# One slot list for all engines in an attention and routed-expert kernel: keys and queries alternate, 16 expert tiles start early

## The chip, the cores and the metric

The kernel runs on one core of one Trainium2 chip. The metric is the device time of one execution in microseconds. The core has five engines with instruction queues of their own, each served strictly in order: TensorE (PE, with its weight loads as PEld), VectorE (DVE), ScalarE (ACT), GpSimd (POOL) and SyncE (SP), which here only issues transfers. They are synchronised by semaphores that are written by hand.

## The reference

The input x has 4 batches of 1024 tokens with 256 features, 4096 tokens in all. Two layers follow, each with a residual and a layer norm:

```python
q = softmax((x @ Wq.T + bq) @ Wfq.T + bfq)      # over all 256 features
k = softmax((x @ Wk.T + bk) @ Wfk.T + bfk)
v = x @ Wv.T + bv
# 16 heads of 16 features
scores = q k^T                                   # per batch and head
probs = scores / sum(scores)                     # no softmax here
x = layernorm(x + probs @ v)

s = x @ sign(tile_sigs).T                        # 8 experts
e = argmax(s)
x = layernorm(x + x @ W[e] + b[e])               # one 256x256 expert per token
```

Because the attention weights are linear in k, probs @ v is q times a 16x16 matrix per head (the sum over tokens of k and v), divided by q times the sum of k. No 1024x1024 matrix is formed, but a batch's queries need the whole batch's keys. The routing needs a token's final first-layer value.

## The kernel before

Tokens are handled in 32 tiles of 128, eight to a batch (`BODY = 8`). Each engine's program is a sequence of loops, `pipelined(engine, turns, body)`, whose body is called for eight steps in each turn. In a step each engine works on tiles at different lags, which `tile_at` computes. The order of each engine's list is fixed by hand; nothing is planned at run time. There are three stages, one after another.

The key stage (functions `keys`, TensorE's from L875) runs over all 32 tiles. The folded weight Wk.T Wfk.T is computed once by `fold` and is split into a rounded high part and a remainder (L577, L579). VectorE splits each transposed token tile in the same way (L604, L606), and TensorE multiplies three of the four combinations, six matmuls (L885). VectorE adds the bias and takes the negated maximum (L595), ScalarE takes the exponential with its sum (L462), VectorE the reciprocal (L612), and ScalarE scales the token tile by it (L468). TensorE sums exp(k)^T x over the eight tiles of a batch in PSUM (L898), with one extra column for the sum of k. At the end of a batch this sum is copied, transposed by TensorE (L920), copied again and multiplied by Wv (L910), and VectorE spreads it over a head mask (L628 to L635). The result `kvd` is kept for four batches, and x is kept in SBUF for all tiles.

The query stage (functions `queries`, TensorE's from L962) runs over all 32 tiles again. SyncE loads the transposed tokens a second time. TensorE projects in plain fp32 (L870), VectorE takes the maximum (L720), ScalarE the exponential (L502). TensorE transposes it (L983), ScalarE copies (L494), TensorE multiplies by `kvd` (L974), VectorE divides by the denominators (L695, L708), adds x (L732) and takes the statistics (L690, L702). ScalarE normalises (L510) into an eight-slot buffer `x1`. GpSimd writes token numbers beside the rows in that buffer (L412), and may do so in a slot only when the slot's former scatter has landed. TensorE transposes the result (L944), ScalarE copies (L526), TensorE multiplies by the signs (L957). Every four tiles VectorE finds the best expert (`route`), TensorE counts ranks (L1002 to L1007), VectorE computes row numbers (`place`, L773), and GpSimd scatters the four tiles' rows to a DRAM buffer with one region per expert (L423). Between keys and queries VectorE adds the identity to the expert weights (L669), which serves the residual.

The expert stage begins when all tokens are scattered. VectorE computes a table of 40 row starts and experts (L788 to L810) from the final counts. SyncE and ScalarE store four padding blocks each behind the regions' ends (`store_pads`, L277). TensorE runs 13 matmuls without use for the result (`keep_warm`, L860). Then 39 expert tiles follow: SyncE loads a tile of rows (L368), TensorE transposes (L1028), ScalarE copies (L537), TensorE multiplies by the tile's expert (L1039), VectorE adds the bias and takes statistics (L822, L833), ScalarE normalises eight tiles later (L556), and GpSimd scatters the rows to the output by token number (L444).

Of the kernel before, what the change touches and what calls it, by code (L numbers as in the profile page):

```python
# [6 lines left out]
F32 = mybir.dt.float32  # L23
F32R = mybir.dt.float32r
BF16 = mybir.dt.bfloat16
# [5 lines left out]
P = 128  # L31
HEADS = 16
EPS = 1e-5
BODY = 8
GROUP = 4

Tile = namedtuple("Tile", "turn slot n least")


def tile_at(turn, turns, step, lag):  # L40


    d = step - lag
    assert -BODY <= d < BODY
    mine = turn if d >= 0 else turn - 1
    if isinstance(turn, int) and not 0 <= mine < turns:
        return None
    least_turn = mine if isinstance(turn, int) else (1 if d >= 0 else 0)
    slot = d % BODY
    return Tile(mine, slot, mine * BODY + slot, least_turn * BODY + slot)  # L50


def wait_tiles(engine, semaphore, tile, plus):

    if isinstance(tile.n, int) and tile.n + plus <= 0:
        return
    assert tile.least + plus >= 1 or isinstance(tile.n, int)
    engine.wait_ge(semaphore, tile.n + plus)


def wait_turns(engine, semaphore, tile, plus, each=1):

    if isinstance(tile.turn, int) and tile.turn + plus <= 0:
        return
    assert tile.least // BODY + plus >= 1 or isinstance(tile.n, int)
    engine.wait_ge(semaphore, (tile.turn + plus) * each)


def wait_groups(engine, semaphore, tile, plus, size=GROUP):

    n = tile.turn * (BODY // size) + tile.slot // size + plus
    if isinstance(n, int) and n <= 0:
        return
    assert tile.least // size + plus >= 1 or isinstance(tile.n, int)
    engine.wait_ge(semaphore, n)


def held(engine, turn, passed):


    if not isinstance(turn, int):
        engine.sem_inc(passed, 1)


def pipelined(engine, turns, body, after_first=None, drain=True):


    for step in range(BODY):
        body(0, step)
    if after_first:  # L90
        after_first()
    with engine.Fori(1, turns) as turn:
        for step in range(BODY):
            body(turn, step)
    for step in range(BODY if drain else 0):
        body(turns, step)


def build(nc, x, xT, Wq, Wk, WfqT, WfkT, WvT, bq, bk, bv, bfq, bfk, sigsT, W, b, out):
    N, E = x.shape  # L100
    X = W.shape[0]
    NT = N // P
    BATCHES = 4
    assert NT == BATCHES * BODY and E == 2 * P
# [6 lines left out]
    TILES_B = -(-((N + X * (P - 1)) // P) // BODY) * BODY  # L111
    TURNS_B = TILES_B // BODY
    EXPERT_TILES = (N + X * (P - 1)) // P
    GROUPS = BODY // GROUP
    MM_LAG = 2
    RING = 4
    NORM_LAG = 8
# [3 lines left out]
    with ExitStack() as ctx:  # L121
# [10 lines left out]
        x_sb = sb("x_sb", [P, NT, E])  # L132
# [3 lines left out]
        wqc = sb("wqc", [P, 2, E])  # L136
# [4 lines left out]
        kvd = sb("kvd", [P, BATCHES, 2, KVW])  # L141
        sign = sb("sign", [P, 2, X])
        ident = sb("ident", [P, P])
        head_mask = sb("head_mask", [P, HH])
        before = sb("before", [P, P], BF16)
        ones = sb("ones", [P, P], BF16)
        eps = sb("eps", [P, 1])
        falling = sb("falling", [P, GROUP, X])
        region_start = sb("region_start", [P, GROUP, X])
        token_id = sb("token_id", [P, NT], I32)  # L150

# [3 lines left out]
        bf_row = sb("bf_row", [P, 2, E])  # L155
        sigs = sb("sigs", [P, 2, X])
        sign_neg = sb("sign_neg", [P, 2, X])
        iota_i = sb("iota_i", [P, 2 * X], I32)

        xT_sb = sb("xT_sb", [P, 2, 2, GROUP * P])  # L160
        xTs = sb("xTs", [P, GROUP, 2, 2, P], F32R)
        neg_s = sb("neg_s", [P, 2, E])
        neg_max = sb("neg_max", [P, 2])
        e_sb = sb("e_sb", [P, GROUP, E])
        zsum = sb("zsum", [P, 2])
        xr = sb("xr", [P, GROUP, E + 1])
        g_sb = sb("g_sb", [P, 2, E + 1])
        gT_sb = sb("gT_sb", [P, 2, E])
        kv_tmp = sb("kv_tmp", [P, 2, P])
        eT_sb = sb("eT_sb", [P, 2, 2, P])  # L170
        rden = sb("rden", [P, 2, 2, HH])
        ctxn = sb("ctxn", [P, 2, E])
        y = sb("y", [P, BODY, E])
        stats = sb("stats", [P, BODY, 6])
        mv = sb("mv", [P, BODY, 2])
        lnv = sb("lnv", [P, BODY])
        rstd = sb("rstd", [P, BODY])
        nmr = sb("nmr", [P, BODY])
        x1 = sb("x1", [P, BODY, ROW])
        x1T = sb("x1T", [P, GROUP, 2, P])  # L180
        best = sb("best", [P, GROUP])
        is_best = sb("is_best", [P, GROUP, X])
        first = sb("first", [P, GROUP])
        onehot = sb("onehot", [P, 2, GROUP + 1, X], BF16)
        at_row = sb("at_row", [P, GROUP, X])
        row_of = sb("row_of", [P, 2, GROUP], I32)
# [4 lines left out]
        ones_x = sb("ones_x", [P, X])  # L191
        tile_end = sb("tile_end", [P, X])
        skip_rows = sb("skip_rows", [P, X])
        iota_j = sb("iota_j", [P, TILES_B], I32)
        j_f = sb("j_f", [P, TILES_B])
        past = sb("past", [P, TILES_B, X])
        skipped = sb("skipped", [P, TILES_B, X])
        off_f = sb("off_f", [P, TILES_B])
        exp_f = sb("exp_f", [P, TILES_B])
        row_tab = sb("row_tab", [P, TILES_B], I32)  # L200
        expert = sb("expert", [P, TURNS_B, BODY])
        packed = sb("packed", [P, TURNS_B, BODY])
        place_value = sb("place_value", [P, BODY])
        packed_f = sb("packed_f", [P, TURNS_B])
        expert_tab = sb("expert_tab", [P, TURNS_B], I32)
        pad_tab = sb("pad_tab", [P, X], I32)
        filler = sb("filler", [P, ROW])

        xs = sb("xs", [P, BODY, ROW])
        xs_id = sb("xs_id", [P, TILES_B], I32)  # L210
        xsT = sb("xsT", [P, RING, 2, P])
        o_sb = sb("o_sb", [P, BODY, E])

        assert X ** BODY <= 1 << 24

        bank = [ctx.enter_context(nc.psum_tensor(f"bank{i}", [P, 512], F32)) for i in range(8)]
        fold_ps, fold_row_ps = bank[2][:, :], bank[6][:, 0:E]
        proj_ps = [bank[0][:, 0:E], bank[1][:, 0:E]]
        g_ps = [bank[3][:, 0:E + 1], bank[4][:, 0:E + 1]]
        gT_ps = [bank[5][:, 0:E], bank[6][:, 0:E]]  # L220
        kv_ps = bank[7][:, 0:E].rearrange("p (h e) -> p h e", h=2)
        eT_ps = bank[2][:, 0:E].rearrange("p (c t) -> p c t", c=2)
        ctx_ps = [bank[3 + i][:, 0:2 * KVW].rearrange("p (h e) -> p h e", h=2) for i in range(2)]
        x1T_ps = bank[5][:, :].rearrange("p (t c n) -> p t c n", t=2, c=2)
        score_ps = bank[6][:, 0:GROUP * X].rearrange("p (t e) -> p t e", t=GROUP)
        rank_ps = bank[7][:, 0:GROUP * X].rearrange("p (t e) -> p t e", t=GROUP)
        f_ps = [bank[i][:, 0:E] for i in (0, 1, 6, 7)]
        xsT_ps = [bank[2 + i][:, 0:E].rearrange("p (c t) -> p c t", c=2) for i in range(RING)]
        count_ps = bank[7][:, 64:64 + X]

# [838 lines left out]
```

## Time and profile before

| what | value |
|---|---|
| median of 3 runs | 245.16 us (244.59 to 246.13) |
| profiled execution, its own time | 244.37 us |
| its span, first to last instruction | 242.6 us |
| mean granted TensorE clock | 0.910 of full speed |
| TensorE / VectorE / ScalarE / GpSimd busy | 82% / 65% / 55% / 31% |
| key stage | from 11 us to about 73 us |
| query stage | about 73 us to 164 us |
| counts, table, padding, last scatters | about 164 us to 175 us |
| expert stage | 175 us to the end |

The profile is of one execution. Times in it are microseconds from the first instruction. A group of instructions is named by its line in the kernel, the engine, the operation and the tiles that it writes and reads; "x32" is a number of instructions. An fp32 matmul appears as two instructions, one of the rounded kind as one. An arrow in brackets names what ended the idle time before an instruction.

### The profile page before, as it was taken

Reading aid. Unit: us, or ns where it says so; the run is one execution under the profiler, and the core shown is the slowest. Engines: PE = TensorE matmul, PEld = TensorE weight load, DVE = VectorE, ACT = ScalarE, POOL = GpSimd, SP = SyncE. Lnnn points to the kernel's source line nnn. Section 1 sums busy time; section 2 is a strip of 40 time slices with the busy share of each in tenths; the row PEclk is TensorE's granted clock in tenths of the full one; section 3 lists DMA queues with packets and bytes.
Section 4 is the critical chain, followed back from the end, with each engine's and each line's share of the span. In section 5 each row is a group of like instructions: output and inputs, shape, how many; then the busy total and the mean of one; then the engine's idle time right before and its main releaser. Section 6 shows DMA issues by size and latency. Waiting matters only on the chain.

```text
span 242.6 us, 5277 instructions
## 1 busy us (share of the span) xinstructions
PE 198.2 (82%) x1201; PEld 168.5 (69%) x1201; DVE 157.5 (65%) x667; ACT 132.3 (55%) x357; POOL 76.0 (31%) x118
## 2 busy tenths in 40 slices
PE   6599999999999887999999999570889999992000
PEld 1489989899888776999988897460368888871000
DVE  0586877877764789888987888518037887875000
ACT  2064565756653375777776777430036797877200
POOL 6000000000000000255164362564101777777770
PEclk9989999999999999999999999755599999998555
DMA  5965065443539502224233110214755686732210
GB/s 153 367 197 168 29 178 163 129 136 92 167 98 372 226 2 84 79 102 146 85 121 109 67 67 25 89 67 145 211 141 155 186 236 209 228 113 95 87 61 0
DMA packets 23395, 32.68 MB, mean 135 GB/s; under 512 B 3245, under 2 KB 17070, under 8 KB 23248
## 3 DMA queue, kind: packets, MB, share of 16 engines
q1 hardware_dynamic: 19056, 23.13, 31.2%
q0 software_dynamic: 3456, 8.66, 9.8%
q10 hardware_dynamic: 864, 0.67, 1.1%
q8 instruction: 7, 0.11, 0.2%
q14 instruction: 12, 0.10, 0.1%
HBM read 22.71 MB, written 10.65 MB: 138 GB/s over the span
## 4 chain that ended last, share of the span: by engine, by line
PE 49%; issue 11%; DVE 11%; POOL 9%; DMA 9%; ACT 5%; DVEq 1%; POOLq 1%; SPq 1%; ACTq 0%
PE bank L1039 13%; PE bank L898 7%; PE bank L870 6%; DMA routed_rows<-x,row_of 5%; PE bank L885 5%; POOL out L444 4%; POOL routed_rows L423 4%; PE bank L1028 4%; PE bank L957 3%; PE bank L944 3%; DMA xT_sb<-in_xT 3%; PE bank L974 3%; ACT e_sb L462 2%; PE bank L910 2%; ACT x L510 1%
## 5 line engine op out<-in xcount | busy, mean ns | idle before, releaser
L423 POOL DMA_INDIRECT routed_rows<-x,row_of x32 | 31.4, 981 | 123.3 <-DVE row_of L773 109.0
L444 POOL DMA_INDIRECT out<-o_sb,xs_id x39 | 37.9, 972 | 27.6 <-ACT o_sb L556 19.1
L1039 PE MATMUL bank<-w_sb,xsT 128*128 x156 | 40.2, 381 | 0.8 <-ACT xsT L537 0.7
L885 PE MATMUL bank<-wkc,xTs 128*128 128x256 f32 x192 | 33.5, 313 | 3.1 <-DVE wkc L579 2.4
L898 PE MATMUL bank<-xr,e_sb 128*128 128x257 f32 x128 | 32.9, 384 | 0.7 <-issue 0.7
L870 PE MATMUL bank<-wqc,xT_sb 128*128 128x256 f32 x128 | 32.9, 380 | 0.0
L885 PEld LDWEIGHTS bank<-wkc,xTs 128*128 128x128 f32 x192 | 27.4, 198 | 5.6 <-DVE wkc L579 2.8
L1039 PEld LDWEIGHTS bank<-w_sb,xsT 128*128 128x128 f32 x156 | 26.7, 190 | 3.5 <-issue 1.4
L462 ACT ACTIVATE e_sb<-neg_s,neg_max 128x256 f32<-128x256 f32 x32 | 16.3, 509 | 23.1 <-DVE neg_max L595 22.6
L822 DVE TENSOR_TENSOR y<-bank,bias_sb 128x256 f32<-128x256 f32 x39 | 16.5, 424 | 17.1 <-PE bank L1039 15.3
L502 ACT ACTIVATE e_sb<-neg_s,neg_max 128x256 f32<-128x256 f32 x32 | 16.3, 508 | 18.3 <-DVE neg_max L720 18.0
L556 ACT ACTIVATE o_sb<-y,nmr,rstd 128x256 f32<-128x256 f32 x39 | 23.3, 598 | 4.2 <-DMA out<-o_sb,xs_id 4.2
L898 PEld LDWEIGHTS bank<-xr,e_sb 128*128 128x128 f32 x128 | 22.2, 189 | 3.7 <-ACT xr L468 1.2
L537 ACT COPY xsT<-bank 128x256 f32<-128x256 f32 x39 | 14.1, 361 | 18.9 <-PE bank L1028 18.8
L870 PEld LDWEIGHTS bank<-wqc,xT_sb 128*128 128x128 f32 x128 | 22.0, 190 | 1.7
L468 ACT ACTIVATE xr<-x_sb,xr 128x256 f32 (+1 forms) x32 | 16.4, 512 | 10.6 <-DVE xr L612 10.6
L974 PE MATMUL bank<-kvd,eT_sb 128*128 (+1 forms) x128 | 21.7, 292 | 0.1
L957 PEld LDWEIGHTS bank<-sign,x1T 128*128 128x128 f32 x128 | 18.1, 209 | 2.9 <-ACT x1T L526 2.1
L510 ACT ACTIVATE x<-y,nmr,rstd 128x256 f32<-128x256 f32 x32 | 17.3, 588 | 4.4 <-POOL x L412 4.1
L957 PE MATMUL bank<-sign,x1T 128*128 128x8 f32 x128 | 17.3, 262 | 1.4 <-ACT x1T L526 1.4
L974 PEld LDWEIGHTS bank<-kvd,eT_sb 128*128 128x128 f32 x128 | 17.8, 190 | 0.7 <-issue 0.2
L595 DVE CUSTOM_DVE_ANT_0 neg_s<-bank,bk_row 128x256 f32<-128x256 f32 x32 | 13.6, 424 | 7.0 <-PE bank L885 3.9
(117 smaller groups left out, 320.5 us busy)
## 6 DMA issues: line engine op xcount, KB each, us to landing
xT_sb<-in_xT SPq DMA_DIRECT2D x16, 512.0 KB, 3.7
xs<-routed_rows SPq DMA_DIRECT2D x39, 132.0 KB, 2.2
x_sb<-in_x SPq DMA_DIRECT2D x8, 512.0 KB, 3.6
w_sb<-in_W SPq DMA_DIRECT2D x2, 1024.0 KB, 8.3
bias_sb<-in_b SPq DMA_DIRECT2D x1, 1024.0 KB, 11.7
out<-o_sb,xs_id POOLq DMA_INDIRECT x39, 2.4
routed_rows<-filler ACTq DMA_DIRECT2D x4, 132.0 KB
routed_rows<-filler SPq DMA_DIRECT2D x4, 132.0 KB
```

What stands on the lines that cost most here:

```text
L423: pool.indirect_dma_start(out=rows, out_offset=bass.IndirectOffsetOnAxis(ap=row_of[:, group, i:i + 1], axis=0), in_=x1[:, slot, :], in_off ...
L444: pool.indirect_dma_start(out=out, out_offset=bass.IndirectOffsetOnAxis(ap=xs_id[:, n:n + 1], axis=0), in_=o_sb[:, n % BODY, :], in_offset ...
L462: act.activation(e_sb[:, t.slot % GROUP, :], neg_s[:, par, :], ACT.Exp, scale=-1.0, bias=neg_max[:, par:par + 1], accum_out=zsum[:, par:pa ...
L510: act.activation(x1[:, t.slot, 0:E], y[:, t.slot, :], ACT.Identity, scale=rstd[:, t.slot:t.slot + 1], bias=nmr[:, t.slot:t.slot + 1]).then ...
L556: act.activation(o_sb[:, slot, :], y[:, slot, :], ACT.Identity, scale=rstd[:, slot:slot + 1], bias=nmr[:, slot:slot + 1]).then_inc(f_norme ...
L822: dve.tensor_tensor(y[:, n % BODY, :], f_ps[n % RING], bias_sb[:, expert_columns(packed_experts, n)], ALU.add).then_inc(f_biased, 1)
L870: last = pe.matmul(proj_ps[t.slot % 2], xT_sb[:, t.slot // GROUP, c, (t.slot % GROUP) * P:(t.slot % GROUP + 1) * P], weights[:, c, :], sta ...
L885: last = pe.matmul(proj_ps[par], xTs[:, t.slot % GROUP, xi, c, :], wkc[:, wi, c, :], start=(xi + wi + c == 0), stop=((xi, c) == (1, 1)))
L898: last = pe.matmul(g_ps[h], e_sb[:, t.slot % GROUP, h * P:(h + 1) * P], xr[:, t.slot % GROUP, :], start=(t.slot == 0), stop=(t.slot == BOD ...
L957: last = pe.matmul(score_ps[:, i, :], x1T[:, i, c, :], sign[:, c, :], start=(c == 0), stop=(c == 1))
L974: last = pe.matmul(ctx_ps[par][:, h, :], eT_sb[:, par, h, :], one(kvd[:, bass.ds(t.turn, 1), h, :]), start=True, stop=True)
L1039: last = pe.matmul(f_ps[r], xsT[:, r, c, :], w_sb[:, c, expert_columns(packed_experts, n)], start=(c == 0), stop=(c == 1))
```

## The change

The three stages become one list of slots, numbered 0 to 135, which all engines walk through in the same order. In each slot an engine does what functions of the slot number give it. Nothing is looped at run time; the programs are unrolled.

- Key tile t stands in slot t up to t = 8, then in every even slot (2t - 8). Query tile t stands in the odd slot 2t + 9. So keys and queries alternate from slot 9 to 54, and the last nine query tiles stand alone in every second slot up to 71.
- The transposed tokens are loaded and split once; eleven split tiles are kept for the queries (`xTs`), and x has 16 slots instead of 32. The query projection uses the split form with six matmuls, as the key projection does.
- The key product is made the other way round: ScalarE scales exp(k) instead of x, and TensorE computes x^T k, which is the transposed sum directly. The four transposes and two copies at a batch's end go. The sum of k is made by GpSimd, one addition per tile (`sum_keys`), and two thin matmuls.
- Two query tiles share one division, one addition of x and one reciprocal on VectorE. The tokens' numbers are written to `x1` once at the start, and `x1` has a slot for each of the 32 tiles. The identity is added to the expert weights by GpSimd.
- The routing table is made three times, after 16, 24 and 32 tiles. The first two tables give eight full expert tiles each, run at every second slot from 64 to 94. The other 23 follow one per slot from slot 98.
- All eight padding blocks are stored by SyncE. The 13 matmuls before the expert tiles go.
- Expert tiles use three PSUM banks in turn for the late tiles and one for the early, instead of four.

The diff, cut to its core (the three slot loops are GpSimd's, ScalarE's and TensorE's):

```diff
+def key_slot(t):
+    return t if t <= BATCH else 2 * t - BATCH
+def query_slot(t):
+    return 2 * t + BATCH + 1
+def pair_slot(p):
+    return query_slot(2 * p + 1)
+def kv_slot(b):
+    return key_slot(BATCH * b + BATCH - 1) + 4
+def g_slot(t):
+    b = t // BATCH
+    return max(key_slot(t) + 2, kv_slot(b - 1) + 2 if b else 0)
+GROUP_SIZES = [8, 4, 4, 4, 4, 4, 4]
+CUTS = [16, 24, 32]
+ROW_TILES = [8, 8, 23]
+EARLY_SLOT = 64
+LATE_SLOT = 98
+SLOTS = 136
+def c_slot(n):
+    return EARLY_SLOT + 2 * n if n < EARLY else LATE_SLOT + n - EARLY
+def norm_slot(n):
+    return c_slot(n) + (11 if n < EARLY else 8)
...
-            with sp.Fori(1, BATCHES) as batch:
-                for half in range(2):
-                    sp.wait_ge(q_ready, (batch - 1) * BODY + (half + 1) * GROUP)
-                    load_xT(batch, half)
-            store_pads(sp, 0)
+            for k, (first_n, count) in enumerate(zip(PHASE_FIRST, ROW_TILES)):
+                last = k == len(CUTS) - 1
+                if last:
+                    sp.wait_ge(pads_ready, 1)
+                    for e in range(X):
+                        end = sp.value_load(pad_tab[0:1, e:e + 1], min_val=0, max_val=FILL)
+                        sp.dma_start(rows[bass.ds(end, P), :], filler[:, :]).then_inc(pads_stored, 16)
+                sp.wait_ge(row_tab_ready, k + 1)
...
+            for S in range(SLOTS):
+                for t in keys.get(S - 2, ()):
+                    sum_keys(t)
+                if S in (33, 35):
+                    expert_weights((S - 33) // 2)
+                for t in scatters.get(S, ()):
+                    scatter_x1(t)
+                for n in norms_c.get(S, ()):
+                    scatter_out(n)
...
+            for S in range(SLOTS):
+                for t in queries.get(S - 2, ()):
+                    save_eT(t)
+                for t in keys.get(S - 1, ()):
+                    scale_keys(t)
+                for p in pairs.get(S - 7, ()):
+                    deviations(p)
+                for p in pairs.get(S - 10, ()):
+                    save_x1T(p)
+                for b in kvs.get(S + 1, ()):
+                    save_gT(b)
+                for p in pairs.get(S - 8, ()):
+                    normalise(2 * p)
+                    normalise(2 * p + 1)
+                if S in FRONT_AT:
+                    exponents(*FRONT_AT[S])
...
+            def project(i, kind, t):
+                weights = wkc if kind == "k" else wqc
...
+                for xi, wi in ((0, 0), (0, 1), (1, 0)):
+                    for c in range(2):
+                        last = pe.matmul(proj_ps[FRONTS[i][0] % 2], xTs[:, t % XT_RING, xi, c, :],
+                                         weights[:, wi, c, :], start=(xi + wi + c == 0), stop=((xi, c) == (1, 1)))
...
+            def key_products(t):
...
+                for c in range(2):
+                    last = pe.matmul(gT_ps[:, c, :], x_sb[:, t % X_RING, c * P:(c + 1) * P], ekn[:, t % E_RING, :],
+                                     start=(k == 0 and c == 0), stop=(k == BATCH - 1), skip_group_check=True)
...
-            keep_warm(13)
+            for S in range(SLOTS):
+                if S in FRONT_AT:
+                    project(*FRONT_AT[S])
+                for t in gs.get(S, ()):
+                    key_products(t)
+                for t in queries.get(S - 2, ()):
+                    query_transposes(t)
+                for t in queries.get(S - 3, ()):
+                    contexts(t)
+                for p in pairs.get(S - 9, ()):
+                    token_transposes(p)
+                for p in pairs.get(S - 11, ()):
+                    scores(p)
+                for b in kvs.get(S, ()):
+                    key_values(b)
+                for g in groups.get(S - 13, ()):
+                    ranks(g)
+                if S - 15 in cut_at:
+                    counts(cut_at[S - 15])
+                if S == 3:
+                    fold(1, wq_loaded)
+                for n in tiles_c.get(S, ()):
...
+                    expert_transposes(n)
+                for n in tiles_c.get(S - 2, ()):
...
+                    expert_products(n, word)
```

VectorE's list has, per slot, in this order: `shifts` of the pair seven slots back, the reciprocal of the key tile one slot back, the mask step of a batch, the denominators and the division of the pair four slots back, the maximum of this slot's tile, the addition of x (five back), the statistics (six back) and the split of the key tile two slots ahead; the routing and table steps are put between these one at a time, and the table after the last tile in one piece.

## Rows read from the trace of the kernel before

**Rows 1.** The page, part 1: busy us, share, instructions.

```profile
PE 198.2 (82%) x1201; PEld 168.5 (69%) x1201; DVE 157.5 (65%) x667; ACT 132.3 (55%) x357; POOL 76.0 (31%) x118
```

**Rows 2.** Windows by stage: length, busy PE, PEld, DVE, ACT, POOL; clock; DMA.

```profile
31.00:61.00 30.00, 29.18 (x184) 26.43 (x184) 23.54 (x97) 18.42 (x53) 0.00 (x0) 1.00 0.45 139
99.00:117.60 18.60, 18.55 (x140) 17.06 (x138) 16.32 (x80) 14.01 (x37) 8.63 (x12) 1.00 0.34 115
170.00:175.00 5.00, 4.56 (x11) 1.64 (x12) 0.34 (x2) 0.00 (x0) 0.95 (x1) 0.50 0.65 197
175.00:182.00 7.00, 6.19 (x33) 4.54 (x32) 1.94 (x5) 2.33 (x7) 0.00 (x0) 1.00 0.60 158
```

**Rows 3.** Timeline: start, us, engine, line; first and ninth key tile.

```profile
11.38 3.94 PE L885 MATMUL bank<-wkc,xTs 128*128 128x256 f32 x18 [2.41 <-DVE wkc L579]
...
26.73 1.06 PE L885 MATMUL bank<-wkc,xTs 128*128 128x256 f32 x6
```

**Rows 4.** Chain of waits: start, us, what; key and query phases.

```profile
66.29 0.89 PE bank L910 x8
...
68.75 0.70 PE bank L885 x6
...
69.45 0.87 PE bank L898 x4
...
99.31 0.87 PE bank L870 x4
...
101.94 0.79 PE bank L957 x8
...
117.99 0.86 PE bank L870 x4
```

**Rows 5.** Groups by line: busy us, mean ns, idle before and releaser.

```profile
L494 ACT COPY eT_sb<-bank 128x256 f32<-128x256 f32 x32 | 11.8, 369 | 6.2 <-PE bank L983 5.6
...
L468 ACT ACTIVATE xr<-x_sb,xr 128x256 f32 (+1 forms) x32 | 16.4, 512 | 10.6 <-DVE xr L612 10.6
...
L822 DVE TENSOR_TENSOR y<-bank,bias_sb 128x256 f32<-128x256 f32 x39 | 16.5, 424 | 17.1 <-PE bank L1039 15.3 <-issue 0.5 <-ACT o_sb L556 0.4
...
L833 DVE BATCH_NORM_STATS2 stats<-y 128x6 f32<-128x256 f32 x39 | 16.2, 418 | 0.0
...
L669 DVE TENSOR_TENSOR w_sb<-w_sb,ident 128x1024 f32<-128x1024 f32 x2 | 2.4, 1214 | 0.0
```

**Rows 6.** Timeline, between the last query tiles and the expert tiles.

```profile
155.71 1.09 ACT L510 ACTIVATE x<-y,nmr,rstd 128x256 f32<-128x256 f32 x2 [2.69 <-POOL x L412]
...
161.71 1.88 PE L957 MATMUL bank<-sign,x1T 128*128 128x8 f32 x8 [0.68 <-ACT x1T L526]
```

**Rows 7.** Timeline of SyncE's queue, padding stores and expert loads.

```profile
166.88 3.91 SPq L277 DMA_DIRECT2D routed_rows<-filler  x4
...
173.26 38.06 SPq L368 DMA_DIRECT2D xs<-routed_rows  x39
```

**Rows 8.** Chain of waits, last projection, last scatter, two expert products.

```profile
147.57 0.86 PE bank L870 x4
...
169.98 3.05 DMA routed_rows<-x,row_of
...
203.85 0.87 PE bank L1039 x4
...
204.93 0.87 PE bank L1039 x4
```

**Rows 9.** Timeline of TensorE just ahead of the expert tiles.

```profile
170.44 5.20 PE L860 MATMUL bank<-ones 128*128 128x512 bf16 x13 [4.74 <-DVE expert_tab L810]
...
175.47 1.44 PE L1028 MATMUL bank<-ident,xs 128*128 128x128 f32 x6
```

**Rows 10.** Timeline of GpSimd, first and last of 39 output scatters.

```profile
186.96 0.97 POOL L444 DMA_INDIRECT out<-o_sb,xs_id  x1 [16.01 <-ACT o_sb L556]
...
235.46 0.97 POOL L444 DMA_INDIRECT out<-o_sb,xs_id  x1 [0.30 <-issue]
```

More of the change, by code:

```diff
@@ L17 @@
-from collections import namedtuple
 from contextlib import ExitStack
@@ L33 @@
 EPS = 1e-5
[L34 to L58, printed above, removed]
@@ L61, in wait_turns @@
[L61 to L75, printed above, removed]
@@ L78, in held @@
[L78 to L96, printed above, removed]
+BATCH = 8
+CHUNK = 4
+def key_slot(t):
+    return t if t <= BATCH else 2 * t - BATCH
@@ L99, in build, with at @@
+def norm_slot(n):
+    return c_slot(n) + (11 if n < EARLY else 8)
+def at(slot_of, count, lag=0):
+    out = {}
+    for i in range(count):
+        out.setdefault(slot_of(i) + lag, []).append(i)
+    return out
 def build(nc, x, xT, Wq, Wk, WfqT, WfkT, WvT, bq, bk, bv, bfq, bfk, sigsT, W, b, out):
@@ L190, in build @@
         tiles_f = sb("tiles_f", [P, X])
[L191 removed]
+        taken = sb("taken", [P, X])
+        avail = sb("avail", [P, X])
         tile_end = sb("tile_end", [P, X])
[L193 to L199, printed above, removed]
@@ L373, in _ @@
+            for slot in range(Y_RING):
+                sp.wait_ge(out_stored[slot], 16 * len(range(slot, EXPERT_TILES, Y_RING)))
         @block.gpsimd
@@ new lines, in place, with step, stepped @@
+                dve.wait_ge(at_row_ready, g + 1)
+                with nc.allow_low_precision(reason="row numbers are whole"):
+                    dve.tensor_reduce(row_of[:, GROUP_FIRST[g]:GROUP_FIRST[g] + size], at_row[:, 0:size, :],
+                                      AX, ALU.add).then_inc(row_ready, 1)
+            table_steps = [0]
+            def step(instruction):
+                table_steps[0] += 1
+                instruction.then_inc(table_step, 1)
+            def stepped():
+                dve.wait_ge(table_step, table_steps[0])
@@ new lines, in expert_products @@
+            def expert_products(n, word):
+                pe.wait_ge(xsT_saved, n + 1)
+                m = last_in_bank(f_bank, n)
+                if m is not None:
+                    pe.wait_ge(f_biased, m + 1)
+                elif f_bank(n) < 2:
+                    pe.wait_ge(neg_ready, LAST_FRONT_OF_BANK[f_bank(n)] + 1)
+                else:
+                    pe.wait_ge(ctxn_ready, PAIRS)
+                for c in range(2):
+                    last = pe.matmul(f_ps(n), xsT[:, n % 4, c, :], w_sb[:, c, expert_columns(word, n)],
+                                     start=(c == 0), stop=(c == 1))
+                last.then_inc(f_ready, 1)
```

1362 lines of the change are left out of this document (690 added, 672 removed).

## The prediction

> **What bounds the kernel now.** I began with the shares of busy time [rows 1]: TensorE is busy 82% of the span, but a share over the whole span mixes stages, so the windows by stage come next [rows 2]. Over 16 key tiles (31 to 61 us) TensorE is busy 29.18 of 30.00 us, over 8 query tiles (99 to 117.6) 18.55 of 18.60, with VectorE at 78% and 88%. Both loops are bound by TensorE, with VectorE next. Between 170 and 175 us TensorE only warms up, at a granted clock of 0.50, then it runs at 1.00. The timeline and the chain of waits give the pitches. The first key product starts at 11.38 us, the ninth at 26.73 [rows 3]. A key tile costs a split projection of 0.70 us and a product of 0.87; a query projection costs 0.87 and each batch's key-value product 0.89 [rows 4]. The projections of nine successive query tiles start at 99.31 to 117.99 us: 18.68/8 = 2.34 us a tile.
>
> After the loops no resource is full. The groups by line give the prices of single steps [rows 5]. ScalarE waits 2.69 us for GpSimd, which must see a slot's scatter land before it writes the next ids, and the last scores take 1.88 us [rows 6], against 0.79 at full clock [rows 4]. Then four padding stores on SyncE (3.91 us, four more on ScalarE beside them) precede the expert loads, from 173.26 us [rows 7]. The last projection ends at 147.57 + 0.86 = 148.4; the last row scatter lands at 169.98 + 3.05 = 173.0; expert products follow every 1.08 us [rows 8]. First expert transposes: 175.5 [rows 9]. From there the limit is not TensorE: 39 output scatters on GpSimd start from 186.96 to 235.46, so (235.46 - 186.96)/38 = 1.276 us each [rows 10], and the 242.6 us end follows.
>
> **The change, part by part.** The sum is made against the profiled execution: span 242.6, its time 244.4 (1.8 around it), median of the runs 245.16, or 0.8 above that.
>
> Start, slots 0 to 8 (nine key tiles, second fold): the same work in the same order, so slot 9 starts at 26.73 + 1.57 = 28.3 us. Added constants on GpSimd end well before 8 us, under the weight loads: nothing.
>
> Slots 9 to 54 (23 pairs of a key and a query slot). TensorE: query tile 2.34 - 0.87 + 0.70 = 2.17, because the split projection is priced as the key one [rows 4]; key tile 0.70 + 0.87 = 1.57; together 3.74. The direct product costs what the old one did and drops the transposes. New is a wait. In an odd slot ScalarE first copies eT, whose transposes TensorE issues only in that slot, and only then scales the keys that the next slot's key product needs. Between those transposes and that product TensorE has one projection (0.70) as cover, ScalarE needs 0.37 + 0.51 [rows 5]. The stall is at least 0.18 (no hand-over time) and at most 0.88 (no cover); I take 0.45, nearer the lower end, for two hand-overs. That gives 4.19, say 4.2. VectorE check: 23.54/16 + 16.32/8 = 3.51 busy per pair [rows 2]; at 88% busy that is 4.0, just under. 23 x 4.2 = 96.6. Less some 3 for the first pairs, which have no scores or contexts yet; plus three key-value steps at 0.89 + 0.40 (two thin products, by the score row: 0.79 for four) = 3.9; plus 1.5 for the first contexts, one slot behind the first key-value product. Slot 55 starts at 28.3 + 99.0 = 127.3. The 2 x 1.21 us that VectorE spent on the expert weights [rows 5] move to GpSimd, idle in that stretch.
>
> Slots 55 to 63 (4.5 query tiles): 2.4 each (2.17, and 2.04/0.88 = 2.3 for VectorE) is 10.8, the fourth key-value step 1.3, the last key product 0.9, and the first table's 19 small VectorE instructions some 1.5: 14.5. Slot 64 at 141.8. The last scatters of tile 15 stand in slot 57 and the table ends near slot 62, so the first expert rows (table, then load) are just in time; taken as no stall.
>
> Slots 64 to 71 (3.5 query tiles, each with an expert tile): TensorE 2.17 + 1.08 = 3.25; VectorE 2.04 + 0.42 + 0.42 + small = 3.0, at 88% 3.4. 3.5 x 3.4 = 11.9; last projection ends at 154.4, six later than before.
>
> The stretch to the late experts: before 175.5 - 148.4 = 27.1. Removed: the wait on ids (own x1 slots; 2.69 for one pair, of which 1.5 lies on the last pair's chain, as ScalarE's logarithm queues behind it), and half-clock work, 1.88 - 0.79 for the scores plus the transposes, 1.3 in all, if the early experts keep TensorE busy. Added: all eight padding stores are on SyncE, 3.9 more [rows 7]; before, their landing and the last row scatter's were level at 173, so all 3.9 shows. Added too: eight early expert tiles stand in the in-order queues of three engines among the steps of the last pair; between nothing and 8 x 1.08 = 8.7; I take 2, as TensorE otherwise idles there. What is queued behind: if tile 8's rows are late in slot 80, scores in slot 82 and all after wait for them. Sum 27.1 - 1.5 - 1.3 + 3.9 + 2 = 30.2: late transposes at 184.6.
>
> The end: before 242.6 - 175.5 = 67.1. 16 tiles fewer in the scatter queue: 16 x 1.276 = 20.4 less. The warm-up is gone: TensorE warmed for some 4.6 us at half clock [rows 9], so about two late tiles run at 2.17 instead of 1.08, +2.2. 48.9.
>
> Span 184.6 + 48.9 = 233.5; with 1.8 and 0.8, **236 us**.
>
> GpSimd gains 28 additions of 128x256 and two of 128x1024. No row shows such an addition there. By the nearest row, VectorE's, it costs 0.42 [rows 5], by GpSimd's slowest instruction 0.97; beside 1.28 per scatter either fits in a 4.2 us pair, so nothing on the path, if it blocks nobody. The Trainium skill (SBUF — State Buffer, "Who interferes with whom") says that a VectorE instruction with two SBUF inputs and a GpSimd one that reads SBUF exclude each other; (GPSIMD Engine Reference, "Performance versus the Vector engine") gives 4.5 us for an addition of 2048 columns, hence an estimate of 0.56 for 256. By that rule up to 0.56 a pair would be added to VectorE's 3.51. No run here shows it yet: in 99 to 117.6 GpSimd only makes descriptors.
>
> **The rivals.** *A, better overlap (0.17)*: ScalarE runs ahead and the pair takes TensorE's 3.74 (for: TensorE was 99.7% busy over query tiles; against: the order of ScalarE's list). 23 x 0.46 = 10.6 less, and 1.5 in the mixed slots: 224. *B, the gain is eaten behind slot 64 (0.17)*: tables, scatters and loads come late for tiles 0 and 8, and the last pair's chain pays for the early experts. For: three in-order engines behind one wait. Price: 2 to 3 at tile 0 and the upper bound of the queueing, 8.7 - 2: 9, 245. *C, VectorE becomes the bound, slower than before (0.16)*: in each pair it must serve both a splitting key tile and a query tile, with GpSimd's addition holding it up. At the 78% it reached in the key loop 3.51 is 4.50, plus one blocked instruction of 0.42: 4.92. 23 x 0.72 = 16.6 more: 253. It decides from 236 + 23 x 0.51, that is a pair of 4.7 us. *D*: that the split projection is no cheaper is hardly possible, since the same six products stand in the key loop.
>
> **How the numbers follow.** Forecast 0.50, its own range 229 to 242 (pair 3.95 to 4.4). About 1% (2.5 us) is what a measurement of this kernel can tell from no change. Faster: 0.50 + 0.17 + 0.03 of B = 0.70; within 1%: 0.14 of B; slower: 0.16. The range 224 to 247 takes in A's centre and B, leaves out C and A's lower tail.
>
> **What would show it.** Per pair: key products of successive even slots 4.2 us apart, with a gap of 0.3 to 0.6 ahead of the key product put down to ScalarE's scaling (A: none; C: VectorE over 90% busy, its two-input instructions longer than 0.43). The split query projection at 0.70. Slot 64's transposes at 142 without a wait on the load. No idle on ids. SyncE's padding row x8 near 7.8 us. The first late tiles at half clock. The last 23 scatters 1.28 us apart. The forecast falls if the pair is over 4.7, or if the last projection is later than 160 us or the late experts begin more than 35 us after it.

## The result and the profile after

The changed kernel takes 253.14 us (median of 4 runs, 252.27 to 254.07), the kernel before beside it 245.27. The ratio is 1.032, 95% interval 1.027 to 1.037. The forecast was 236 us, faster than before: wrong in sign and in size. The profiled execution took 254.07 us with a span of 252.3, where the sum of the forecast had 233.5.

The page of the changed kernel, its shares of busy time and its granted clock by fortieths of the span:

```profile
PE 200.9 (80%) x1253; PEld 172.6 (68%) x1253; DVE 158.6 (63%) x628; ACT 128.7 (51%) x353; POOL 100.6 (40%) x133
...
PEclk9589999999999999999999999995976559999655
```

TensorE's share is 80% against 82% [rows 1]; the span grew by 10 us. GpSimd has 25 us more work. The granted clock falls from about 170 us on and is back at full from about 208 us.

A table by stage shows where the forecast failed. The stages are cut at events that the timeline of the changed kernel shows; "forecast" is the working of the prediction. The prediction has 30.2 us for the stretch from the last projection to the late transposes as a whole. It is split here afterwards, by the kernel before, whose padding table (its timeline) stands 17.3 us after its last projection:

```profile
165.73 0.17 DVE L788 TENSOR_TENSOR pad_tab<-bank,region_start 128x8 int32<-128x8 f32 x1
```

So 17.3 - 1.5 - 1.3 + 2 = 16.5 us are forecast up to the table, and 13.7 behind it.

| stretch | forecast us | measured us | difference |
|---|---|---|---|
| start to first key product | 11.4 | 13.4 | +2.0 |
| to the first query projection (slot 9) | 16.9 | 17.3 | +0.4 |
| slots 9 to 54, keys and queries paired | 99.0 | 96.3 | -2.7 |
| slot 55 to the end of the last projection | 27.1 | 31.8 | +4.7 |
| to the padding table | 16.5 | 29.3 | +12.8 |
| to the first late transposes | 13.7 | 16.6 | +2.9 |
| to the end | 48.9 | 47.6 | -1.3 |
| sum | 233.5 | 252.3 | +18.8 |

The start varies by itself: in twelve profiles, two of this kernel and ten of variants, the first key product lies between 10.8 and 13.4 us. TensorE's first product of weights, which waits for them to land, starts between 5.9 and 8.1 us there. The paired slots went nearly as forecast. Two thirds of the miss lie between the last projection and the padding table.

**The paired slots.** The chain of waits of the changed kernel, ScalarE's key scaling (L533) and TensorE's key product (L999); columns are start, duration, what:

```profile
111.93 0.52 ACT ekn L533
112.49 1.13 PE bank L999 x4
...
115.76 0.52 ACT ekn L533
116.42 1.10 PE bank L999 x4
...
120.11 0.52 ACT ekn L533
120.67 1.13 PE bank L999 x4
```

Key products follow 3.9 and 4.3 us apart, and each starts just when the scaling ends. The 23 pairs took 96.3 us, 4.19 each with all extras; the forecast had 99.0, or 4.30 each with its extras, and 4.2 without them. So the wait was there as forecast, and the extras were priced some 3 us too high.

**GpSimd beside VectorE.** The timeline around the additions of the identity to the expert weights (L469):

```profile
77.62 2.82 POOL L469 TENSOR_TENSOR w_sb<-w_sb,ident 128x1024 f32<-128x1024 f32 x1
...
78.14 2.45 DVE L661 CAST xTs<-xT_sb 128x256 fp32r<-128x256 f32 x1
...
81.11 0.98 PE L983 MATMUL bank<-wkc,xTs 128*128 128x256 f32 x6 [1.30 <-DVE xTs L663]
...
82.50 2.37 POOL L469 TENSOR_TENSOR w_sb<-w_sb,ident 128x1024 f32<-128x1024 f32 x1
...
83.00 1.88 DVE L733 SCALAR_TENSOR_TENSOR nmr<-mv,rstd 128x2 f32<-128x2 f32 x1 [0.60 <-ACT rstd L540]
...
85.15 0.28 DVE L661 CAST xTs<-xT_sb 128x256 fp32r<-128x256 f32 x1
```

A cast (L661) that takes 0.28 us at 85.15 takes 2.45 at 78.14, and a product of two columns (L733) 1.88, each from its own start until GpSimd's addition has ended. TensorE then waits 1.30 us for the split.

**From the last projection to the padding table.** TensorE's timeline:

```profile
158.02 1.07 PE L983 MATMUL bank<-wqc,xTs 128*128 128x256 f32 x6
...
178.03 0.95 PE L1058 MATMUL bank<-sign,x1T 128*128 128x8 f32 x8
...
184.84 0.19 PE L1082 MATMUL bank<-onehot,ones 128*128 128x8 f16 x1 [1.01 <-DVE onehot L766]
...
193.07 2.07 PE L1110 MATMUL bank<-w_sb,xsT 128*128 x4 [3.13 <-DVE yc L861]
...
204.66 0.64 PE L1097 MATMUL bank<-ident,xs 128*128 128x128 f32 x2
```

The last projection starts at 158.02 us, the last scores at 178.03, the counts at 184.84; so 20.0 us from projection to scores, where the kernel before took 161.71 - 147.57 = 14.1 us [rows 6, 8]. VectorE's timeline in the same stretch:

```profile
180.61 0.42 DVE L861 TENSOR_TENSOR yc<-bank,bias_sb 128x256 f32<-128x256 f32 x1 [0.94 <-PE bank L1110]
...
181.02 0.18 DVE L740 TENSOR_REDUCE best<-bank 128x4 f32<-128x32 f32 x1
...
187.73 0.42 DVE L861 TENSOR_TENSOR yc<-bank,bias_sb 128x256 f32<-128x256 f32 x1 [2.52 <-PE bank L1110]
188.07 0.16 DVE L792 CAST pad_tab<-bank 128x8 int32<-128x8 f32 x1
...
192.19 0.41 DVE L861 TENSOR_TENSOR yc<-bank,bias_sb 128x256 f32<-128x256 f32 x1
```

The scores of the last pair end at 178.98, yet VectorE looks for the best expert (L740) only at 181.02. Ahead of it in its list stands the bias of an early expert tile (L861), which waits for TensorE's product. The counts are done at 185.0 us, but the padding table (L792) is written at 188.07, again right behind such a bias, which had kept VectorE waiting 2.52 us. TensorE in turn stands still for 3.13 us before the product at 193.07, since VectorE makes the whole table (188.07 to about 191.9 us) before it serves the bias at 192.19.

SyncE's queue, padding and late loads:

```profile
189.05 8.11 SPq L412 DMA_DIRECT2D routed_rows<-filler  x8
198.87 5.76 SPq L425 DMA_DIRECT2D xs<-routed_rows  x8
```

Padding takes 8.11 us in place of 3.91 on each of two queues [rows 7], and late loads start 9.8 us after the padding began. But TensorE begins the late transposes only at 204.66, when it is through with the last early tiles. The windows by stage (length, then busy PE, PEld, DVE, ACT, POOL, the clock, DMA):

```profile
170.00:180.00 10.00, 9.00 (x38) 7.38 (x38) 4.11 (x18) 4.91 (x13) 5.83 (x6) 0.66 0.49 159
180.00:190.00 10.00, 6.43 (x28) 3.94 (x26) 4.80 (x24) 3.53 (x10) 6.33 (x7) 0.83 0.25 89
190.00:206.00 16.00, 10.27 (x27) 7.00 (x27) 6.49 (x25) 4.04 (x11) 6.30 (x7) 0.55 0.61 193
```

At a granted clock of 0.55 an early tile's products take 2.07 us, where those at 157.34 us, at full clock, took 1.03; the tiles follow at 3.2 us. From 173 to 179 us TensorE is busy without a break at a granted clock of 0.50 to 0.70. But over the whole way from the last projection to the padding table (158.8 to 188.07 us) it is busy 21.9 of 29.3 us and VectorE 16.8. So no engine fills that stretch: much of it is waits between engines.

### The profile page after: what moved, and what is told of

It is laid out like the page before. It is cut to its first block, busy times and chain, and to the rows that moved or that the text cites. A ratio compares the mean times of both kernels' runs of the same rounds, so it can differ in the third digit from the quotient of the medians.

```text
span 252.3 us, 4878 instructions
## 1 busy us (share of the span) xinstructions
PE 200.9 (80%) x1253; PEld 172.6 (68%) x1253; DVE 158.6 (63%) x628; ACT 128.7 (51%) x353; POOL 100.6 (40%) x133
## 4 chain that ended last, share of the span: by engine, by line
PE 64%; DVE 13%; issue 8%; ACT 6%; DMA 3%; POOL 3%; DVEq 1%; POOLq 0%; SPq 0%; ACTq 0%
PE bank L1110 13%; PE bank L983 12%; PE bank L999 11%; PE pair_banks L1033 6%; PE bank L1058 5%; ACT ekn L533 3%; PE bank L1097 3%; PE bank L1043 3%; DMA w_raw<-in_WfkT 3%; POOL out L500 3%; PE pair_banks L1110 2%; PE bank L1023 2%; PE bank L957 2%; DVE yc L861 2%; PE bank L1010 2%
## 5 line engine op out<-in xcount | busy, mean ns | idle before, releaser
L484 POOL TENSOR_TENSOR esum<-esum,ekn 128x256 f32<-128x256 f32 x24 | 18.3, 761 | 53.8 <-ACT ekn L533 53.8
L999 PE MATMUL bank<-ekn,x_sb 128*128 128x256 f32 x128 | 34.2, 393 | 4.0 <-ACT ekn L533 4.0
L1110 PEld LDWEIGHTS bank<-w_sb,xsT 128*128 128x128 f32 x124 | 25.2, 225 | 12.8 <-issue 10.1
L983 PE MATMUL bank<-wkc,xTs 128*128 128x256 f32 x192 | 31.5, 301 | 2.5 <-DVE xTs L663 2.5
L861 DVE TENSOR_TENSOR yc<-bank,bias_sb 128x256 f32<-128x256 f32 x31 | 13.1, 423 | 28.6 <-PE bank L1110 27.6
L983 PE MATMUL bank<-wqc,xTs 128*128 128x256 f32 x192 | 31.0, 297 | 0.0
L526 ACT COPY eT_sb<-bank 128x256 f32<-128x256 f32 x32 | 11.9, 371 | 37.1 <-PE bank L1023 37.1
L562 ACT ACTIVATE ek<-neg_s,neg_max 128x256 f32<-128x256 f32 x32 | 16.1, 504 | 25.5 <-DVE neg_max L673 25.5
L999 PEld LDWEIGHTS bank<-ekn,x_sb 128*128 128x128 f32 x128 | 22.0, 189 | 9.5 <-ACT ekn L533 6.2
L983 PEld LDWEIGHTS bank<-wkc,xTs 128*128 128x128 f32 x192 | 25.5, 191 | 4.2 <-DVE xTs L663 3.1
L1033 PE MATMUL pair_banks<-kvd,eT_sb 128*128 128x136 f32 x128 | 21.0, 286 | 6.8 <-DVE ctxn L710 3.3
L1033 PEld LDWEIGHTS pair_banks<-kvd,eT_sb 128*128 128x128 f32 x128 | 18.6, 190 | 10.1 <-ACT eT_sb L526 6.4
L983 PEld LDWEIGHTS bank<-wqc,xTs 128*128 128x128 f32 x192 | 25.2, 189 | 0.2
L593 ACT ACTIVATE o_sb<-yc,c_nmr,c_rstd 128x256 f32<-128x256 f32 x39 | 22.8, 597 | 4.2 <-DVE c_nmr L867 3.0
L533 ACT ACTIVATE ekn<-ek,rz 128x256 f32<-128x256 f32 x32 | 16.4, 511 | 6.6 <-DVE rz L680 6.6
L673 DVE CUSTOM_DVE_ANT_0 neg_s<-bank,bk_row 128x256 f32<-128x256 f32 x32 | 13.4, 420 | 7.2 <-PE bank L983 7.1
L673 DVE CUSTOM_DVE_ANT_0 neg_s<-bank,bq_row 128x256 f32<-128x256 f32 x32 | 13.4, 418 | 6.9 <-PE bank L983 6.8
```

The lines of the kernel that those rows point to most:

```text
L484: pool.tensor_tensor(esum[:, b % 2, :], first_in, ekn[:, t % E_RING, :], ALU.add).then_inc(esum_ready, 1)
L533: act.activation(ekn[:, t % E_RING, :], ek[:, t % 2, :], ACT.Copy, scale=rz[:, t % 2:t % 2 + 1]).then_inc(ekn_ready, 1)
L593: act.activation(o_sb[:, slot, :], yc[:, slot, :], ACT.Identity, scale=c_rstd[:, n:n + 1], bias=c_nmr[:, n:n + 1]).then_inc(f_normed, 1)
L673: dve.tensor_tensor_reduce(neg_s[:, i % 3, :], proj_ps[FRONTS[i][0] % 2], row[:, :], -1.0, 3.0e38, ALU.add, ALU.min, neg_max[:, i % 3:i % ...
L861: dve.tensor_tensor(yc[:, n % Y_RING, :], f_ps(n), bias_sb[:, expert_columns(word, n)], ALU.add).then_inc(f_biased, 1)
L983: last = pe.matmul(proj_ps[FRONTS[i][0] % 2], xTs[:, t % XT_RING, xi, c, :], weights[:, wi, c, :], start=(xi + wi + c == 0), stop=((xi, c) ...
```

## The experiments

Ratios are to the kernel before, run beside each; the changed kernel has 1.032 (first measurement) and 1.033 (second).

### e1, e10: the weights' identity on VectorE again

The removed lines stood in GpSimd's list (two additions of 128x1024), the added ones stand in VectorE's (eight of 128x256).

```diff
...
-                if S in (33, 35):
-                    expert_weights((S - 33) // 2)
...
+                if 37 <= S <= 51 and S % 2 == 1:
+                    expert_weights((S - 37) // 2)
...
```

> The changed kernel with one move undone: the identity is added to the expert weights by VectorE again, in eight pieces of 128x256 in the odd slots 37 to 51, instead of GpSimd's two instructions of 128x1024 in slots 33 and 35. Port theory (a GpSimd addition that reads SBUF shuts out VectorE's casts and two-input instructions; in the trace of the changed kernel the two additions of 2.82 and 2.37 us stand beside a cast of 2.45 us instead of 0.29 and a two-element product of 1.88 us instead of 0.16): the stall at 77 to 86 us goes, 4 to 5 us less than the changed kernel, about 248.5 us. Rival (VectorE is full in this stretch and only trades places): the eight pieces cost 8 x 0.42 = 3.4 us on its path, so between 0 and 2 us less, 251 to 253 us.

Measured: 252.47 us, ratio 1.038 (1.032 to 1.045). No gain over the changed kernel could be told: the port theory's 4 to 5 us were not there, the rival's "0 to 2" is what the run allows. In its trace the key products of slots 33 to 38, 4.29, 5.08 and 4.83 us apart in the changed kernel, are 4.29, 3.92 and 4.27 apart. So the changed kernel and this variant were run again side by side, with more runs of each:

> The changed kernel itself, on the same chip as the next two runs, so that differences of one or two per cent between them can be told. Expected 253 us and 3.2% over the kernel before, by its first measurement.

Measured: 252.76 us, ratio 1.033 (1.029 to 1.037). As expected.

> The identity added to the expert weights by VectorE in eight pieces, a second time and in more rounds, beside the changed kernel. The first run's median was within 1 us of the changed kernel's, on another chip run; its trace has the key products of slots 34 to 40 closer by 1.5 to 2 us. Port theory in its smaller form (GpSimd's two large additions hold VectorE up, but only what exceeds the slack of two slots shows): 1 to 3 us less than the changed kernel. Rival (the pieces on VectorE cost the same): no difference beyond 0.5 us.

Measured: 250.92 us, ratio 1.0257 (1.022 to 1.029), 1.8 us below the changed kernel beside it. The small form of the port theory holds: the two additions held VectorE up for some 4 us (2.45 - 0.28 and 1.88 - 0.16), but under 2 of them reach the end. The Trainium skill (SBUF — State Buffer, "Who interferes with whom") says that a VectorE cast in its two-port mode, or an instruction with two SBUF inputs, and a GpSimd instruction reading SBUF exclude each other for the whole instruction. The trace agrees in both times: 1.88 us against 0.16 for the product of two columns, 2.45 against 0.29 for the cast. Which mode that cast ran in no row shows.

### e2: key scaling ahead of the eT copy on ScalarE

```diff
-                for t in queries.get(S - 2, ()):
-                    save_eT(t)
                 for t in keys.get(S - 1, ()):
                     scale_keys(t)
+                for t in queries.get(S - 2, ()):
+                    save_eT(t)
```

> The changed kernel with two calls swapped in ScalarE's slot: it scales the keys before it copies eT. Order theory (the key product waits about 0.5 us in each pair of slots for the scaling that stands behind the eT copy): the wait ahead of the key product goes, the pair of slots falls from 4.15 to 3.75 us, 23 x 0.4 = 9 us less, about 244 us. Rival (VectorE or the eT copy, now later, becomes the limit at once): pair stays at 4.0 or more, at most 3 us less, 250 us or more.

Measured: 245.20 us, ratio 1.0055 (1.002 to 1.009), some 7 us below the changed kernel; from first key product to last projection 138.2 us instead of 145.3. The 23 pairs take 89.8 us in place of 96.3, with key products in the later slots 3.6 us apart instead of 4.15. The order theory had the right cause and nearly the right size.

### e6: transposes ahead of the projection on TensorE

```diff
+                for t in queries.get(S - 2, ()):
+                    query_transposes(t)
                 if S in FRONT_AT:
                     project(*FRONT_AT[S])
                 for t in gs.get(S, ()):
                     key_products(t)
-                for t in queries.get(S - 2, ()):
-                    query_transposes(t)
```

> The changed kernel with one move in TensorE's slot: the transposes of the query tile two slots back come ahead of this slot's projection. Hand-over theory (in the query-only slots contexts follow the transposes with nothing between, so the eT copy of 0.37 us and its hand-overs stand open; in the paired slots the same copy delays the key scaling): both waits get the projection of 0.70 us as cover, 23 x 0.4 + 8 x 0.6 = 14 us less, about 239 us. Rival (VectorE or the normalising on ScalarE is the next limit right away): no more than the swap on ScalarE gave, 8 us less, 245 us or more.

Measured: 241.71 us, ratio 0.988 (0.983 to 0.992). That is 11 us below the changed kernel, some 4 more than the swap on ScalarE gave, and 2.7 short of the theory's 239. The 23 pairs take 89.4 us, nearly as in e2; from slot 55 to the last projection it is 30.0 us in place of 31.8, less than the theory's 8 x 0.6. TensorE's timeline in the paired slots:

```profile
112.35 1.03 PE L999 MATMUL bank<-ekn,x_sb 128*128 128x256 f32 x4
113.21 0.63 PE L1033 MATMUL pair_banks<-kvd,eT_sb 128*128 128x136 f32 x4
114.24 0.42 PE L1023 MATMUL bank<-ident,eq 128*128 128x128 f32 x2
114.41 0.95 PE L983 MATMUL bank<-wqc,xTs 128*128 128x256 f32 x6
115.20 0.88 PE L983 MATMUL bank<-wkc,xTs 128*128 128x256 f32 x6
115.92 1.03 PE L999 MATMUL bank<-ekn,x_sb 128*128 128x256 f32 x4
```

Transposes (L1023), both projections (L983), the key product (L999) and contexts (L1033) now stand back to back, and these two key products are 3.57 us apart (3.6 on average over the later slots).

### e3: no early expert tiles

```diff
-CUTS = [16, 24, 32]
-ROW_TILES = [8, 8, 23]
-PHASE_FIRST = [0, 8, 16]
...
-LATE_SLOT = 98
+CUTS = [32]
+ROW_TILES = [39]
+PHASE_FIRST = [0]
...
+LATE_SLOT = 88
...
```

> The changed kernel without early expert tiles: one table after all 32 tiles, 39 expert tiles one per slot from slot 88. Queue theory (the early tiles, standing in three in-order lists among the steps of the last pair, stretch the way from the last projection to the padding table from about 17 to 28.5 us and then hold up the late tiles, so that they give back what they save): last projection at about 155 us, padding table 17 us later, late experts 12 to 13 us after that, end as in the changed kernel within 3 us, 250 to 255 us. Rival (the early tiles do save their 16 x 1.276 = 20 us of the scatter queue, and the loss lies elsewhere): 265 us or more.

Measured: 254.12 us, ratio 1.045 (1.037 to 1.053). That is 1 to 3 us above the changed kernel, where the rival wanted 265: sixteen tiles begun early save next to nothing. The last projection ends at 152.3 us, and VectorE's padding table stands at

```profile
168.33 0.17 DVE L792 CAST pad_tab<-bank 128x8 int32<-128x8 f32 x1 [0.19 <-PE bank L1082]
```

so 16.0 us after it, where the changed kernel needs 29.3. The last four rows of the table by stage are 28.1, 16.0, 13.7 and 69.3 us here, against 31.8, 29.3, 16.6 and 47.6. So the early tiles give back 21.7 us at the end, and cost 3.7 + 13.3 + 2.9 = 19.9 us ahead of it. The run also shows what the query-only slots cost without expert tiles (timeline):

```profile
137.80 0.73 PE L1033 MATMUL pair_banks<-kvd,eT_sb 128*128 128x136 f32 x4 [0.46 <-ACT eT_sb L526]
...
139.20 0.95 PE L983 MATMUL bank<-wqc,xTs 128*128 128x256 f32 x6
...
139.99 0.38 PE L1023 MATMUL bank<-ident,eq 128*128 128x128 f32 x2
...
140.41 0.37 ACT L526 COPY eT_sb<-bank 128x256 f32<-128x256 f32 x1 [1.31 <-PE bank L1023]
...
140.84 0.73 PE L1033 MATMUL pair_banks<-kvd,eT_sb 128*128 128x136 f32 x4 [0.46 <-ACT eT_sb L526]
```

Contexts (L1033) at 137.80 and 140.84, 3.04 us apart where the forecast had 2.4 for a query tile. TensorE waits 0.46 us for the eT copy (L526), for in its list contexts follow the transposes (L1023) with nothing between.

### e4, e7: early tiles behind the last pair's chain

```diff
-EARLY_SLOT = 64
-LATE_SLOT = 98
...
+EARLY_SLOT = 88
+LATE_SLOT = 104
...
-    return EARLY_SLOT + 2 * n if n < EARLY else LATE_SLOT + n - EARLY
+    return EARLY_SLOT + n if n < EARLY else LATE_SLOT + n - EARLY
...
```

The same edit gives all tiles three PSUM banks in turn and a normalising lag of eight slots.

> The changed kernel with the 16 early tiles moved behind the last pair's chain: one per slot in slots 88 to 103, normalised eight slots later, three PSUM banks in turn, and the late tiles from slot 104. They then run while the padding is stored and the late rows are loaded. Queue theory: the way from the last projection to the padding table is 17 to 18 us, the first output scatter comes about 12 us after the table, and 39 scatters at 1.276 us and 6 us follow: 155 + 17.5 + 12 + 49.8 + 6 + 1.8 = 242 us. Rival (the stretch is long because TensorE's clock falls there or because the padding is late, not because of the order): no gain over the changed kernel, 250 us or more.

Measured: 247.34 us, ratio 1.017 (1.012 to 1.021). That is 5 us less than the changed kernel, half of what was expected. The padding table stands at 170.42, 16.9 us after the last projection: this part of the theory holds. What was lost instead is in SyncE's queue (first early loads, padding, late loads):

```profile
134.82 46.61 SPq L425 DMA_DIRECT2D xs<-routed_rows  x16
182.20 9.13 SPq L412 DMA_DIRECT2D routed_rows<-filler  x8
193.20 23.54 SPq L425 DMA_DIRECT2D xs<-routed_rows  x23
```

Padding begins 11.8 us after its table. The loads of tiles 8 to 15 stand ahead of it, and each waits for one of eight row slots to come free. So e7 has sixteen row slots; to make room for them in SBUF, the output tiles take the place of the raw weights, which are no longer needed then:

```diff
-    XT_RING, X_RING, E_RING, Y_RING, XS_RING = 11, 16, 4, 8, 8
+    XT_RING, X_RING, E_RING, Y_RING, XS_RING = 11, 16, 4, 8, 16
...
```

> The kernel with the 16 early tiles behind the chain, and 16 instead of 8 slots for loaded rows (the output tiles take the place of the raw weights in SBUF). Queue-of-SyncE theory (there the loads of tiles 8 to 15 wait for a free slot, and the padding stands behind them: padding began at 182.2 us although its table was ready at 170.4, and TensorE stood still for 8 us at 187): the padding starts at once, the gap goes, GpSimd's 39 scatters run back to back from 182 us: 7 us less than with 8 slots, 240 us. Rival (the landing of the padding or of the rows is the limit): less than 3 us less, 244 us or more.

Measured: 239.29 us, ratio 0.982 (0.975 to 0.989), 8 us below e4:

```profile
133.90 30.76 SPq L425 DMA_DIRECT2D xs<-routed_rows  x16
170.31 8.10 SPq L412 DMA_DIRECT2D routed_rows<-filler  x8
180.12 21.48 SPq L425 DMA_DIRECT2D xs<-routed_rows  x23
```

Padding begins 0.9 us after its table (169.40), and output scatters start from 181.48 to 230.09 us, 38 steps of 1.28 us, without a gap.

### e5: TensorE kept busy

```diff
...
+                if 74 <= S <= 97:
+                    for _ in range(3):
+                        pe.matmul(bank[1][:, :], ones[:, :], ones[:, None, :].to_broadcast([P, 4, P]),
+                                  start=True, stop=True)
```

> The changed kernel with three matmuls of 128x512 on constants ahead of each of slots 74 to 97 on TensorE, into a bank that is free there (their results are not used), to keep its clock up. Queue theory (the chain of hand-overs behind early tiles sets that stretch, the clock only adds to it): the products of the early tiles at 193 to 203 us go from 2.07 to 1.03 us each and the scores at 171 from 1.84 to 0.95, 4 to 6 us less at best, but the added matmuls take 3 x 0.22 us in 24 slots where they aren't hidden: between 5 less and 5 more than the changed kernel. Clock theory (half clock is what makes the stretch long): 10 us less or more, 243 us or below.

Measured: 251.21 us, ratio 1.028 (1.023 to 1.032), some 1 us below the changed kernel; the intervals of the two overlap. Windows, with the columns of those of the changed kernel above:

```profile
170.00:180.00 10.00, 9.62 (x57) 6.66 (x56) 4.24 (x19) 4.67 (x14) 6.77 (x7) 1.00 0.42 136
180.00:190.00 10.00, 8.52 (x49) 5.12 (x47) 5.61 (x28) 3.31 (x8) 5.58 (x7) 1.00 0.26 93
```

The clock is at 1.00 where it was 0.66 and 0.83, and yet the way from the last projection to the padding table is 29.8 us, not shorter than 29.3. By itself the run doesn't settle what the clock costs, as the added matmuls take time of TensorE too. But two other figures do. Over the changed kernel's 29.3 us the granted clock is 0.83 on average, so full clock could give back at most 29.3 x 0.17 = 5.0 us, an estimate from these rows. And e3 and e4 go the same way in 16.0 and 16.9 us at a lower clock; the windows of e3 and of e4 in that stretch:

```profile
152.00:168.00 16.00, 10.36 (x63) 8.55 (x61) 7.75 (x33) 6.87 (x16) 6.04 (x6) 0.68 0.16 59
```

```profile
160.00:170.00 10.00, 5.45 (x30) 4.68 (x30) 3.86 (x23) 2.68 (x6) 3.88 (x4) 0.55 0.15 55
```

So a low clock is not what makes 16 us into 29.

### e8, e11: everything together

e8 has both swaps, the early tiles behind the chain and sixteen row slots; e11 is e8 without the swap on ScalarE.

> Everything together: transposes ahead of the projection on TensorE, key scaling ahead of the eT copy on ScalarE, early tiles behind the chain, 16 slots for loaded rows. By the theories 240 - 14 = 226 us. If the two swaps overlap with each other or VectorE becomes the limit: 232 us. Rival: the savings don't add up, 238 us or more.

Measured: 229.88 us, ratio 0.940 (0.936 to 0.944). It beats both kernels, 15 us below the kernel before and 23 below the changed one, and lies between the 226 us of the theories and the 232 us of overlapping swaps. Its page, shares and clock:

```profile
PE 186.2 (82%) x1253; PEld 167.2 (73%) x1253; DVE 155.0 (68%) x628; ACT 130.4 (57%) x353; POOL 99.4 (44%) x133
...
PEclk9999999999999999999999999965699999997555
```

> The kernel with everything but the swap on ScalarE: transposes ahead of the projection, early tiles behind the chain, 16 row slots. If TensorE's move alone removes the wait (the eT copy then ends before the scaling is due, whatever the order on ScalarE), the swap is idle and this takes 230 us as well. If both are needed: 234 us or more.

Measured: 230.37 us, ratio 0.943 (0.940 to 0.946). Beside TensorE's move the swap on ScalarE brings nothing that can be told: both repair the same wait.

## Why the prediction was wrong

**Right.** The start and slots 0 to 8 (16.9 forecast, 17.3 measured). The pairs of slots: the 23 took 96.3 us, 99.0 forecast, and the later key products follow at 4.17 us, 4.2 forecast, bound by the wait for the key scaling behind the eT copy. e2 and e6 each take the wait away and the pitch falls to 3.6. The split query projection costs what the key projection does. From the late transposes to the end it was 48.9 us forecast, 47.6 measured, with scatters at 1.276 us and a start at a granted clock of 0.50. The eight padding stores took 8.1 us, 7.8 forecast.

**Slots 55 to 71, +4.7.** The step that failed is "2.4 each (2.17, and 2.04/0.88 = 2.3 for VectorE)". It counted busy time alone. I had priced the open eT copy in the paired slots, and did not look whether its cover, the key product and the projection, was still there when the keys ran out. It was not: 3.04 us a query tile in e3. In slots 63 to 71, with expert tiles, it was 4.0 where I had 3.4. The step by itself, from slot 55 to the last projection: e7, without expert tiles there, takes 28.2 us; e8, which differs from it by the two swaps alone, 24.7. The expert tiles were priced about right: 3.5 us forecast, 3.7 more in the changed kernel than in e3.

**The last pair's chain, +12.8, the main fault.** The step reads: "eight early expert tiles stand in the in-order queues of three engines among the steps of the last pair; between nothing and 8 x 1.08 = 8.7; I take 2, as TensorE otherwise idles there". Both the value and the upper bound were wrong. The bound took an expert tile as 1.08 us of TensorE time, to be fitted into idle time. But an early tile is a chain of its own, TensorE, ScalarE, TensorE, VectorE, and each engine stands at its step of that chain before it may take the next step of the last pair. The two chains alternate instead of overlapping. The runs show it: 16.0, 16.9 and 17.6 us with no early tile in that stretch (e3, e4, e8), 29.3 with them; 16.5 was forecast with 2 us for them. Eight tiles thus cost 12 to 13 us here, against a gain of 8 x 1.276 = 10.2 in the scatter queue.

**Behind the padding table, +2.9.** I let the late tiles wait for padding and rows alone. VectorE's table in one piece and the tail of the early tiles, at a granted clock of 0.55, held TensorE until 204.66 us. Without early tiles (e3) the stretch is 13.7 us, as forecast.

**The rivals.** B, "the gain is eaten behind slot 64", named the mechanism and had too small a price: 9 us, 245 in all. C gave the measured time, 253, by the wrong way. VectorE did not become the bound; it was busy 79% of slots 9 to 54 in the changed kernel, and the pair took 4.19 us and not 4.92. GpSimd's additions did shut it out, as C says, but that is worth 1.8 us (e10). That C's number fits is chance.

What stays open: e10 settles the two large additions only. The 28 small ones (0.73 us each when nothing is in their way) beside VectorE's casts (0.32 us on average without the long one, 0.29 in the kernel before) weren't moved, so their price on the path was not measured. Why the first key product comes at 10.8 us in one profile and at 13.4 in another was not looked into beyond the first weights' landing.

## What to carry to other kernels

An instruction that is put into an in-order list costs not only its own time but also the wait that it brings, and everything behind it pays (12 to 13 us here for eight tiles of 1.08 us): when a second chain is threaded through the slots of a first, count each chain's hand-overs as serial at every engine that both visit, even where no engine is busy. Fill a stretch of latency with work that starts after the last critical step has been issued, as e7 and e8 do, and look at every queue that the moved work passes, transfer queues too. Where a wait has cover, name it, and check at which slot the cover ends.

## What was not expected of the hardware

VectorE's instructions beside a GpSimd addition of 128x1024 (2.82 and 2.37 us) take as long as that addition: a cast 2.45 us instead of 0.29, a product of two columns 1.88 instead of 0.16. A GpSimd addition of 128x256 takes 0.73 us in the median (0.72 to 1.04), above the prediction's estimate of 0.56 from the Trainium skill (GPSIMD Engine Reference, "Performance versus the Vector engine"), which scaled its 4.5 us for 2048 columns in proportion. At a granted clock of 0.55 (190 to 206 us of the changed kernel) an expert tile's products took 2.07 us against 1.03, yet holding the clock at 1.00 with added matmuls (e5) brought no more than 1 us in all, the time of those matmuls included.
